# Packing two output channels into one TensorE product in a binarized convolution, and moving a subtraction from VectorE to TensorE

**Trace summary.** The page is one execution under the profiler, slowest core; times in us unless marked ns, Lnnn a source line. Parts: engine busy times, 40 slices in busy tenths (PEclk is TensorE's granted clock), DMA queues, the critical chain, the costliest instruction groups (busy, mean ns, idle before and its releaser), DMA issues.

```text
span 2722.3 us, 44549 instructions
## 1 busy us (share of the span) xinstructions
PE 2618.1 (96%) x13680; PEld 1353.0 (50%) x13680; DVE 2379.4 (87%) x5192; ACT 2219.5 (82%) x3526; POOL 2191.9 (81%) x2188
## 2 busy tenths in 40 slices
PE   3989999999999999999999999999999999999988
PEld 1444555555555555555555555555555555555433
DVE  6998899898999989899898999989899898978764
ACT  5778888888888888887888888888888887888865
POOL 2878888888888888888888888888888888888754
PEclk9999999999999999999999999999999999999999
DMA  8344656656656656656656656656566656544333
GB/s 301 97 132 130 210 192 217 215 187 224 210 187 221 212 189 222 209 195 215 210 191 221 208 196 218 205 196 221 203 203 213 204 198 213 193 160 159 116 116 124
DMA packets 247742, 526.22 MB, mean 193 GB/s; under 512 B 25281, under 2 KB 25281, under 8 KB 247490
## 3 DMA queue, kind: packets, MB, share of 16 engines
q1 hardware_dynamic: 204864, 389.08, 41.0%
q0 software_dynamic: 40960, 134.25, 16.3%
q10 hardware_dynamic: 1682, 0.04, 0.0%
HBM read 389.06 MB, written 135.27 MB: 193 GB/s over the span
## 4 chain that ended last, share of the span: by engine, by line
PE 74%; DVE 8%; POOL 6%; ACT 5%; issue 5%; DMA 1%; ACTq 0%; POOLq 0%; DVEq 0%; SPq 0%
PE dwp L943 16%; PE pwp L955 13%; PE sim L899 12%; PE sim L901 12%; PE sim L900 12%; PE back L923 6%; POOL rows L426 2%; PE misc L885 2%; POOL g_lo L393 2%; ACT g_ring L502 1%; DVE back L750 1%; DVE X L758 1%; DVE bn L656 1%; ACT mid L558 1%; POOL sq_sum L386 1%
## 5 line engine op out<-in xcount | busy, mean ns | idle before, releaser
L899 PE MATMUL sim<-dT_hi,g_hi 128*128 128x512 f16 x2048 | 776.5, 379 | 23.7 <-POOL g_lo L393 18.2
L393 POOL TENSOR_TENSOR g_lo<-g_ring,g_hi 128x512 f16<-128x512 f32 x512 | 594.7, 1162 | 252.6 <-ACT g_hi L510 250.1
L901 PE MATMUL sim<-dT_hi,g_lo 128*128 128x512 f16 x2048 | 776.8, 379 | 0.0
L900 PE MATMUL sim<-dT_lo,g_hi 128*128 128x512 f16 x2048 | 776.7, 379 | 0.0
L515 ACT ACTIVATE sq_ring<-X,aff_q 128x512 f32<-128x512 f32 x512 | 412.8, 807 | 343.2 <-POOL sq_sum L386 343.2
L426 POOL DMA_INDIRECT rows<-table,row_at x512 | 492.5, 962 | 188.2 <-issue 113.1
L943 PE MATMUL dwp<-plane,diag 128*128 128x512 bf16 x2304 | 547.4, 382 | 17.5 <-ACT mid L558 10.2
L724 DVE MAX8 tops<-sim 128x8 f32<-128x512 f32 x512 | 354.6, 693 | 149.3 <-PE sim L901 147.8
L955 PE MATMUL pwp<-mid,pw 128*128 128x512 fp8e4 x2048 | 484.7, 380 | 0.4 <-ACT mid L558 0.4
L502 ACT ACTIVATE g_ring<-X,aff_g 128x512 f32<-128x512 f32 x512 | 412.8, 806 | 78.9 <-POOL g_lo L393 77.2
L522 ACT ACTIVATE g_sel<-X,aff 128x512 f32<-128x512 f32 x512 | 412.0, 805 | 0.0
(11 more groups left out here) (91 smaller groups left out, 3276.9 us busy)
## 6 DMA issues: line engine op xcount, KB each, us to landing
X<-in_x SPq DMA_DIRECT2D x256, 512.0 KB, 5.7
out<-X SPq DMA_DIRECT2D x256, 512.0 KB, 3.8
x_next<-in_x SPq DMA_DIRECT2D x448, 256.0 KB, 4.5
rows<-table,row_at POOLq DMA_INDIRECT x512, 6.1
rows<-in_L_conv_negative_dict SPq DMA_DIRECT2D x1, 1024.0 KB, 5.6
X<-in_L_conv_w_pw SPq DMA_DIRECT2D x1, 1024.0 KB, 8.4
bnv<-in_L_conv_g ACTq DMA_DIRECT2D x2, 2.0 KB, 6.6
bnv<-in_L_conv_b ACTq DMA_DIRECT2D x2, 2.0 KB, 7.1
```

The lines of the kernel that those rows point to most:

```text
L393: pool.tensor_tensor(g_lo[:, g % 2, k], g_ring[:, k % 2], g_hi[:, g % 2, k], ALU.subtract).then_inc(lo_ok, 1)
L899: t_.matmul(sim[t % 2][:], g_h, dT_hi[:, k], start=(k == 0), stop=False)
L900: t_.matmul(sim[t % 2][:], g_h, dT_lo[:, k], start=False, stop=False)
L901: last = t_.matmul(sim[t % 2][:], g_l, dT_hi[:, k], start=False, stop=(k == KC - 1))
```

**Timings so far.**

- time, median of 3 runs: 2729.14 us (2727.11 to 2730.18)
- profiled execution: 2724.04 us, span 2722.3 us
- PE (matmuls) busy: 2618.1 us, 96%
- DVE (VectorE) busy: 2379.4 us, 87%
- ACT (ScalarE) busy: 2219.5 us, 82%
- POOL (GpSimd) busy: 2191.9 us, 81%
- granted TensorE clock: 0.998 of full
- ACT, one unit: `halves` two of 711 ns, `lower` 576 ns, `mid` 800 and 759 ns: 
- DVE, one MAX8 or FIND_INDEX8: 693, 690 ns

**Reference program.**

```python
x = x + L0(_gn(x))     # x: (16, 512, 64, 64) fp32; _gn: 32 groups of 16 channels
# L0: nearest of 512 dictionary rows by cosine, put in place of the pixel's channels
#     where it is near enough:
sim = einsum('bchw,nc->bnhw', f_norm, d_norm); index = argmin((1 - sim) * 0.5, axis=1)
out = x * (1 - replace_map) + negative_dict[index] * replace_map
x = x + L1(_gn(x))
# L1: sign of x -> 3x3 depthwise conv with the signs of w_dw -> batchnorm
#     -> sign -> 1x1 conv (512 -> 512) with the signs of w_pw -> batchnorm
out = conv(binarize(x), binarize(w_dw), groups=512); out = batchnorm(out, g1, b1, m1, v1)
out = conv(binarize(out), binarize(w_pw));           out = batchnorm(out, g2, b2, m2, v2)
```

**Modification.** A column of the 1x1 weights now holds two output channels, the sign of one plus 1/1024 of the sign of the other, in fp16. There are 16 pairs per image in place of 32 results. A pair takes four products; VectorE rounds the sum to the first channel's whole number (`whole`, fp16), TensorE takes that off in PSUM with a product by minus the identity, VectorE scales and adds the second channel, TensorE puts `whole` back in PSUM by the identity, and VectorE scales and adds the first channel. These lie in steps s, s + 1, s + 2, s + 2 and s + 3. The lower half of a depthwise sum is taken off by a TensorE product in place of VectorE. In the last round the units start two steps earlier and the pairs lie one to a step, there with four PSUM banks; ScalarE's `mid` work stands ahead of its other work there. Some set-up work finds the rounding points. Small tiles are moved into other tiles' memory, GpSimd makes two more identities, and the loads are issued one step sooner after their store.

```diff
+PACK = 1024.0
...
+TAIL = STEPS * NI
+TAIL_PAIRS = (NI - 1) * CS - KC
...
-    if q < NI - 1:
-        return STEPS * (q + 1) + 8 + 2 * i
-    return STEPS * NI + 8 + i
+    if q == NI - 1:
+        return TAIL + 6 + i
+    return STEPS * (q + 1) + 8 + 2 * i - (1 if (q, i) == (NI - 2, CS - 1) else 0)
...
-    if q < NI - 2 or (q < NI - 1 and u < NU - 1):
-        return STEPS * (q + 1) + 9 + 2 * KC * (u + 1) + m // 2 * 2
-    if q < NI - 1:
-        return STEPS * NI + 8 + m // 4
-    return STEPS * NI + 9 + KC * (u + 1) + m // 2
+    if q == NI - 1:
+        return TAIL + 7 + KC * (u + 1) + m
+    if q == NI - 2 and u == NU - 1:
+        return TAIL + 7 + m
+    if q == NI - 2 and u == NU - 2 and m > 0:
+        return TAIL + 2 + m
+    return STEPS * (q + 1) + 9 + 2 * KC * (u + 1) + 2 * m
...
+def pair_bank(n):
+
+    return n % 2 if n < TAIL_PAIRS else (n - TAIL_PAIRS) % 4
...
-PRODUCTS = by_step((product_step(q, u, m), (q, u, m)) for q in range(NI) for u in range(NU)
-                   for m in range(2 * KC))
+PAIRS = [(q, u, m) for q in range(NI) for u in range(NU) for m in range(KC)]
+PRODUCTS = by_step((product_step(*pair), pair) for pair in PAIRS)
+SPLITS = by_step((product_step(*pair) + 1, pair) for pair in PAIRS)
+SECOND_ADDS = by_step((product_step(*pair) + 2, pair) for pair in PAIRS)
+FIRST_ADDS = by_step((product_step(*pair) + 3, pair) for pair in PAIRS)
...
-        pw = sb("pw", [P, KC, C], FP8)
+        pw = sb("pw", [P, KC, 2, P], FP16)
...
+        def back_bank(g, k):
+
+            return sim[k - 1] if g == BLOCKS - 1 and k in (1, 2) else back
+
+        def pair_sums(n):
+
+            return (pwp + sim)[pair_bank(n)]
...
+                if step >= TAIL + NT:
+                    for q, i in UNITS.get(step - 2, []):
+                        mids(q, i, 1)
+                        mids(q, i, 0)
...
+            v.tensor_scalar(bn_packed[:], bn_i[:, 1, :], PACK, None, ALU.mult)
+            v.scalar_tensor_tensor(pw[:].rearrange("p k j c -> p (k j) c"), sign_pairs[:, :, 1], 1.0 / PACK,
+                                   sign_pairs[:, :, 0], ALU.mult, ALU.add)
+            v.tensor_tensor(sign_products, sign_pairs[:, :, 1], sign_pairs[:, :, 0],
+                            ALU.mult).then_inc(overlap_in, 1)
+
+            def rounding_points():
+
+                dve.wait_ge(overlap_mm, 1)
+                then(v.tensor_scalar(overlap, pwp[0][:, 0:2], 0.5, None, ALU.mult))
+                then(v.tensor_scalar(nearest, overlap, ROUND, ROUND, ALU.add, ALU.subtract))
+                then(v.tensor_tensor(odd_half, overlap, nearest, ALU.subtract))
+                then(v.scalar_tensor_tensor(odd, odd_half, 4.0, odd_half, ALU.mult, ALU.mult))
+                v.tensor_scalar(round_at[:], odd, ROUND, None, ALU.add).then_inc(weights_ok, 1)
 
...
-            def take_lower_off(q, i):
-
-                dve.wait_ge(lower_ok, q * CS + i + 1)
-                v.scalar_tensor_tensor(dwp[i % 2][:], lower[:, i % 2], -1.0 / UNIT, dwp[i % 2][:], ALU.mult,
-                                       ALU.add).then_inc(upper_ok, 1)
-
-            def finish(q, u, m):
-
-                n = m % KC
-                dve.wait_ge(pw_ok, 2 * CS * q + 2 * KC * u + m + 1)
-                dve.wait_ge(bias_ok, q * CS + KC * u + n + 1)
-                xv = X[:, q % 2, n, px(u + m // KC * NU)]
-                v.scalar_tensor_tensor(xv, pwp[m % 2][:], bn_i[:, 1, n:n + 1], xv, ALU.mult,
-                                       ALU.add).then_inc(out_ok, 1)
+            def split_pair(q, u, m):
+
+                n, j = q * CS + KC * u + m, m % 2
+                dve.wait_ge(pw_ok, n + 1)
+                at_least(dve, placed_ok, n - 1)
+                v.tensor_scalar(whole[:, j], pair_sums(n)[:], round_at[:, j:j + 1], round_at[:, j:j + 1], ALU.add,
+                                ALU.subtract).then_inc(whole_ok, 1)
+
+            def add_first(q, u, m):
+
+                n, k = q * CS + KC * u + m, 2 * (m % 2)
+                dve.wait_ge(placed_ok, n + 1)
+                dve.wait_ge(bias_ok, q * CS + KC * u + k + 1)
+                xv = X[:, q % 2, k, px(u + m // 2 * NU)]
+                v.scalar_tensor_tensor(xv, pair_sums(n)[:], bn_i[:, 1, k:k + 1], xv, ALU.mult,
+                                       ALU.add).then_inc(first_ok, 1)
+
+            def add_second(q, u, m):
+
+                n, k = q * CS + KC * u + m, 2 * (m % 2) + 1
+                dve.wait_ge(rest_ok, n + 1)
+                dve.wait_ge(bias_ok, q * CS + KC * u + k + 1)
+                xv = X[:, q % 2, k, px(u + m // 2 * NU)]
+                v.scalar_tensor_tensor(xv, pair_sums(n)[:], bn_packed[:, k:k + 1], xv, ALU.mult,
+                                       ALU.add).then_inc(second_ok, 1)
...
-                for q, u, m in PRODUCTS.get(step - 1, []):
-                    finish(q, u, m)
+                for q, u, m in FIRST_ADDS.get(step, []):
+                    add_first(q, u, m)
+                for q, u, m in SPLITS.get(step, []):
+                    split_pair(q, u, m)
+                for q, u, m in SECOND_ADDS.get(step, []):
+                    add_second(q, u, m)
                 if g < BLOCKS:
                     if t == NT - 1:
                         take_norm(g)
                     top(g, t)
-                if p and s == MEAN_AT:
-                    stream_mean(p - 1)
-                if returned(step):
-                    keep(*returned(step))
+                if step in MEANS:
+                    stream_mean(MEANS[step])
+                early = RETURNS.get(step, [])[:1]
+                for gb, k in early:
...
-                for q, i in UNITS.get(step - 1, []):
-                    take_lower_off(q, i)
...
+            def take_lower_off(q, i):
+                pe.wait_ge(lower_ok, q * CS + i + 1)
+                t_.matmul(dwp[i % 2][:], minus_units[:], lower[:, i % 2], start=False, stop=True,
+                          skip_group_check=True).then_inc(upper_ok, 1)
+
             def pointwise(q, u, m):
 
-                n = m % KC
+                n, j = q * CS + KC * u + m, m % 2
                 if m == 0:
                     pe.wait_ge(mid_ok, 2 * (q * CS + KC * (u + 1)))
-                pe.wait_ge(out_ok, 2 * CS * q + 2 * KC * u + m + 1)
+                if n < TAIL_PAIRS + 4:
+                    at_least(pe, first_ok, min(n - 1, TAIL_PAIRS))
+                else:
+                    pe.wait_ge(first_ok, n - 3)
+                if n == TAIL_PAIRS + 2:
+                    pe.wait_ge(x1_ok, KC * BLOCKS)
                 for k in range(KC):
-                    last = t_.matmul(pwp[m % 2][:], pw[:, k, n * P:(n + 1) * P],
-                                     mid[:, u % 2, k, m // KC], start=(k == 0), stop=(k == KC - 1))
+                    last = t_.matmul(pair_sums(n)[:], pw[:, k, j], mid[:, u % 2, k, m // 2], start=(k == 0),
+                                     stop=(k == KC - 1))
                 last.then_inc(pw_ok, 1)
 
+            def take_whole_off(q, u, m):
+                pe.wait_ge(whole_ok, q * CS + KC * u + m + 1)
+                t_.matmul(pair_sums(q * CS + KC * u + m)[:], minus16[:], whole[:, m % 2], start=False, stop=True,
+                          skip_group_check=True).then_inc(rest_ok, 1)
+
+            def place_whole(q, u, m):
+                pe.wait_ge(second_ok, q * CS + KC * u + m + 1)
+                t_.matmul(pair_sums(q * CS + KC * u + m)[:], ident16[:], whole[:, m % 2], start=True, stop=True).then_inc(placed_ok, 1)
+
+            pe.wait_ge(overlap_in, 1)
+            for j in range(2):
+                for k in range(KC):
+                    last = t_.matmul(pwp[0][:, j:j + 1], sign_products[:, 2 * k + j], ones16[:], start=(k == 0),
+                                     stop=(k == KC - 1))
+            last.then_inc(overlap_mm, 1)
...
+                for q, u, m in SECOND_ADDS.get(step, []):
+                    place_whole(q, u, m)
                 for q, u, m in PRODUCTS.get(step, []):
                     pointwise(q, u, m)
+                for q, i in UNITS.get(step - 1, []):
+                    take_lower_off(q, i)
+                for q, u, m in SPLITS.get(step, []):
+                    take_whole_off(q, u, m)
...
```

More of the change, by code:

```diff
@@ L78, in unit_step @@
 def unit_step(q, i):
-    if q < NI - 1:
-        return STEPS * (q + 1) + 8 + 2 * i
-    return STEPS * NI + 8 + i
+    if q == NI - 1:
+        return TAIL + 6 + i
+    return STEPS * (q + 1) + 8 + 2 * i - (1 if (q, i) == (NI - 2, CS - 1) else 0)
 def product_step(q, u, m):
-    if q < NI - 2 or (q < NI - 1 and u < NU - 1):
-        return STEPS * (q + 1) + 9 + 2 * KC * (u + 1) + m // 2 * 2
-    if q < NI - 1:
-        return STEPS * NI + 8 + m // 4
-    return STEPS * NI + 9 + KC * (u + 1) + m // 2
+    if q == NI - 1:
[7 more added lines that the diff above has]
+    return n % 2 if n < TAIL_PAIRS else (n - TAIL_PAIRS) % 4
 def bias_step(q, i):
     step = unit_step(q, i)
```

(154 more changed lines are left out.)

29 lines of the change are left out of this document (11 added, 18 removed).

**After the run.** About level: a run takes 0.28% less time than it did.

The changed kernel takes 2718.76 us (median of 9 runs, 2717.32 to 2720.37), the kernel before 2725.56 us (9 runs, 2722.3 to 2730.18). The ratio is 0.9972, with a 95% interval of 0.9962 to 0.9982: 0.28% faster.

What follows compares the result with a forecast made beforehand. The prediction took TensorE to bound the middle of the run, with VectorE the nearest danger. From 2729 us it took 41 us off the middle and 8 off the last round and added 2 for set-up: 2682 us, range 2662 to 2708.

Steps and rivals of the forecast that it cites:

- The middle of the run: Stretch bound by TensorE: 52 us saved over 15 images, a fifth taken off for VectorE's lateness, 41 us remain.
- TensorE's work falls by 3.5 us per image: 1x1 convolution: 128 products per image become 112, 16 fewer at 0.216 us each, saving 3.5 us per image.
- What TensorE no longer does comes off the time, as long as VectorE does not become the limit: Middle of the run: TensorE, busy 154.36 of 155 us, is the bound, so its 52 us over 15 images count.
- VectorE, at 91 to 93%, is where some of the gain may be lost, a fifth of it: Middle of the run: VectorE's busy share rises to about 93%; its lateness takes a fifth off, leaving 41 us.
- The wait for the second add: Each pair's chain: TensorE waits in the same step for VectorE's second add before placing the whole part; some gain lost.
- The rival time of 2743 us: VectorE cannot keep pace: 0.3 us wait per pair, 256 pairs cost 77 us against 63; chance of slower 0.09.
- the 3 and 2 us of costs: Last round and set-up: the last products, as four pairs, give 3 us back; set-up adds some 2 us.
- The last round gets 8 us shorter: Last round: units save 11 us, the last 32 products as four pairs give 3 us back, net 8 us less.
- A unit was to fall to ScalarE's 3.6 us: Last round: with signs ahead of other work, a unit falls from 4.28 us to ScalarE's 3.6, 11 us less.
- The drain behind the last unit: End of the last round: the last 32 products, 7.57 us, become four pairs, costing 3 us back.
- The forecast's four pairs: End of the last round: twelve VectorE operations at about 0.72 us take 8.6 us, plus a few handovers.
- The set-up adds 2 us: Set-up at the start of the kernel: the change adds some 2 us.

**Why the prediction was wrong.**

The prediction gave 2682 us, 47 us less than before, in a range of 2662 to 2708 us; the kernel takes 2718.76 us, 7 us less than the kernel before beside it.

The main cause: TensorE was taken to be the only limit in the middle of the run, and a second one lay right under it. GpSimd and ScalarE wait for each other in a closed loop of 20.08 us per block, while TensorE's most common block took 20.15 us before. With 16 products per image left out of the kernel before, and nothing else touched, the kernel took 2718.96 us, as little gain as the change had. With one GpSimd subtraction of the changed kernel done for half of the pixels (1163 to 674 ns) it took 2666.84 us, 52 us less, and TensorE led the chain with 79%. That ScalarE is the loop's other half is read from the chain and the waits; no run made it faster. The middle of the run was forecast 41 us shorter and became 12.4 us shorter; the last round was forecast 8 us shorter and became 6.1 us longer.

Point by point:

- *TensorE's work falls by 3.5 us per image.* Right. The products counted as forecast, each 0.216 us apart, and its work went from 161.6 to 158.1 us per image. The Trainium skill, "TensorE: Matmul & The Clock Gate", section "Wait — 56ns, not 53.3ns?", has 215.7 ns from start to start for 512 columns at 2.4 GHz; this trace agrees, with a granted clock of 1.00 and 0.216 us.
- *What TensorE no longer does comes off the time, as long as VectorE does not become the limit.* This step failed. Of 3.5 us per image 0.9 came off, where the room above the loop, 0.07 us per block, is 0.6 us per image. The evidence was in the trace of the kernel before: between 700 and 2000 us ScalarE stood 167.5 us until GpSimd had summed its squares, and GpSimd 104.4 us until ScalarE had rounded the normalized values (`g_hi`), each waiting for the other. Both engines were set aside by their busy share of 84%. But a busy share does not add up a wait that goes round: 84% each, with the other's work in their gaps, was full. The Trainium skill, "Perfetto Trace Analysis", section "Identifying the Most-Contended Engine", says to find the bottleneck by occupancy (for TensorE by other measures) and to work on the highest first. Here VectorE was busy 93% of the stretch and GpSimd 85%; taking 10 us in 155 off VectorE gave under 1 us and the shorter subtraction on GpSimd 52 us, so by this trace the order was the other way round, and the measurement decides.
- *VectorE, at 91 to 93%, is where some of the gain may be lost, a fifth of it.* The busy share was right (143.79 us in 155), the place wrong: with VectorE's statistics taken over 64 of 512 elements the kernel took 2717.92 us, no different from the changed kernel. The wait for the second add that was named is real but lies behind the loop: with the product that puts the whole part back moved to the start of the next step the time was 2718.41 us. Only with GpSimd's subtraction shortened does it cost time, 1.2 us of the 3.5 us per image, a third and not a fifth. With that subtraction shortened in both kernels, the change is worth 28.7 us (2695.55 to 2666.84 us). The rival time of 2743 us did not come; it also left out the 3 and 2 us of costs that the forecast's own sum has, with which it would be 2748 us.
- *The last round gets 8 us shorter.* It got 6 us longer, from the last block's first product to the end (135.8 to 141.9 us), and two terms of it failed. A unit was to fall to ScalarE's 3.6 us; it took 4.38 us, because the product that takes the lower half off stood behind five products of the pairs in TensorE's order, and ScalarE's sign and the next depthwise products wait for it: 2.12 + 1.08 + 0.22 + 0.79 us and the handovers in one series. With that one product moved up, a unit took 3.47 us and the kernel 2704.24 us. The drain behind the last unit was put at 3 us more; from that unit's first product to the end it went from 18.1 to 25.8 us, 7.7 more. Behind the last unit came six pairs, not four, and they follow each other at 2.82 us: the second add (0.75 us), the product that puts the whole part back (0.39), the next pair's four products (0.88), their split (0.81) and the next second add, in one series. VectorE's three operations are 2.3 us of that, and it stood 0.48 us per pair for the product that puts the whole part back. The forecast's four pairs, at 8.6 us of VectorE and a few handovers, were too few and too short. This second term is read from the trace alone; no run changed it.
- *The set-up adds 2 us.* It added 2.6 us before the first similarity product.

Together the terms give 2.6 - 12.4 + 6.1 = -3.7 us, the difference of the two profiled spans. The medians of nine runs differ by 6.8 us, as single runs of the kernel before lie up to 8 us apart.

**What to carry to other kernels.**

Before a saving on the leading engine is booked, look for the next limit, and not by busy shares: two engines at 84% that waited for each other in turn were a full loop here. Its period can be read from the trace by following those two waits round once; what was left between it and the present period, 0.07 us per block or 0.6 us per image, was most of the 0.9 us per image that the saving of 3.5 us brought. An operation that is moved to another engine should stand as early in that engine's step as its inputs allow: one product of 0.22 us behind five others cost 0.9 us per unit of the last round here.

**What the runs showed beyond that.**

VectorE's rounding split, with an fp32 input in PSUM and an fp16 output in SBUF, took 801 ns for 128 x 512, longer than the subtraction that reads two tensors and writes to PSUM (690 ns). GpSimd's subtraction took 674 ns for 256 columns and 1163 for 512. If its time grows evenly with the columns, which two sizes cannot show, 185 ns of it do not depend on them (2 x 674 - 1163), an estimate.
